# Constant multiplies on TensorE inside its waits, in a four-layer gated cross-attention network

**Profile.** How to read it: one execution, slowest core, us unless ns; L and a number is a source line. 1 busy time by engine, 2 the same in 40 slices (tenths; PEclk the granted TensorE clock), 3 DMA queues, 4 the chain that set the end, 5 groups by cost and what they waited for, 6 DMA issues and landing times.

```text
span 546.7 us, 6977 instructions
## 1 busy us (share of the span) xinstructions
PE 455.0 (83%) x2352; PEld 360.1 (66%) x2352; DVE 333.9 (61%) x829; ACT 242.2 (44%) x507; POOL 241.5 (44%) x196
## 2 busy tenths in 40 slices
PE   3765279999999979992799893997998889869787
PEld 2644168888878747781587672894776579737586
DVE  5787829554484466856444558577774630479963
ACT  1474136666667647520235333013554258434451
POOL 1197927677777830411387549014441000125430
PEclk9697659999999999955599997698999799989999
DMA  8500000000000073000000000002000000000001
GB/s 352 208 1 0 0 2 1 1 1 0 2 0 2 1 314 150 1 1 1 0 1 1 1 2 0 0 7 102 0 1 0 2 0 1 1 0 1 2 0 40
DMA packets 2195, 16.39 MB, mean 30 GB/s; under 512 B 368, under 2 KB 1008, under 8 KB 1264
## 3 DMA queue, kind: packets, MB, share of 16 engines
q1 hardware_dynamic: 2160, 15.94, 7.3%
HBM read 15.42 MB, written 0.52 MB: 29 GB/s over the span
## 4 chain that ended last, share of the span: by engine, by line
PE 45%; POOL 21%; DVE 20%; issue 9%; ACT 3%; DMA 1%; POOLq 0%; DVEq 0%; ACTq 0%
POOL rounded_scores L409 10%; POOL rounded_probsT L409 5%; PE banks L727 4%; PE banks L764 4%; PE banks L914 3%; PE banks L865 3%; PE banks L867 3%; PE banks L866 3%; PE banks L734 3%; DVE smax L1637 2%; DVE ln_h L1413 2%; DVE ln_stats L1397 2%; PE banks L957 2%; PE banks L965 2%; DVE in_first L1431 1%
## 5 line engine op out<-in xcount | busy, mean ns | idle before, releaser
L361 POOL TENSOR_TENSOR ln_rstd<-ln_var_eps,half_neg 128x2 f32<-128x2 f32 x32 | 22.6, 706 | 148.2 <-DVE ln_var_eps L1402 148.0
L1587 DVE TENSOR_TENSOR scores<-region,banks 128x512 f32<-128x512 f32 x64 | 43.8, 687 | 49.7 <-POOL rounded_scores L409 21.6
L1273 ACT ACTIVATE region<-banks 128x512 f32<-128x512 f32 x68 | 40.7, 598 | 52.1 <-PE banks L658 39.4
L409 POOL TENSOR_TENSOR rounded_scores<-scores,rounded_probsT 128x512 fp32r<-128x512 f32 x43 | 55.8, 1297 | 17.6 <-ACT rounded_probsT L1280 17.6
L1208 ACT ACTIVATE scores<-scores 128x512 f32<-128x512 f32 x48 | 30.3, 631 | 56.4 <-DVE scores L1638 33.2
L734 PEld LDWEIGHTS banks<-in_first,scores 128*128 128x128 f32 x192 | 23.9, 145 | 33.8 <-issue 14.3
L1280 ACT CAST rounded_probsT<-scores 128x512 fp32r<-128x512 f32 x64 | 39.3, 613 | 5.1 <-DVE scores L1587 5.0
L1431 DVE SCALAR_TENSOR_TENSOR in_first<-banks,tanh_gain,in_first 128x256 f32<-128x256 f32 x32 | 15.2, 476 | 42.0 <-PE banks L985 30.7
L1301 ACT CAST rounded_probsT<-scores 128x512 fp32r<-128x512 f32 x32 | 19.8, 620 | 43.3 <-PE banks L867 26.4
L734 PE MATMUL banks<-in_first,scores 128*128 128x128 f32 x192 | 30.4, 282 | 9.9 <-ACT scores L1208 5.5
L656 PE MATMUL banks<-rounded_probsT,rounded_w_high 128*128 128x512 f32 x68 | 27.8, 409 | 11.1 <-POOL rounded_probsT L409 10.7
(11 more groups left out here) (288 smaller groups left out, 1238.9 us busy)
## 6 DMA issues: line engine op xcount, KB each, us to landing
in_moe0a<-p_moe0a SPq DMA_DIRECT2D x1, 2176.0 KB, 12.0
in_moe0b<-p_moe0b SPq DMA_DIRECT2D x1, 2176.0 KB, 17.5
w_high<-p_mixw SPq DMA_DIRECT2D x1, 2080.0 KB, 8.0
in_moe0a<-p_moe2a SPq DMA_DIRECT2D x1, 2048.0 KB, 12.5
in_moe0b<-p_moe2b SPq DMA_DIRECT2D x1, 2048.0 KB, 17.8
w_high<-p_gqa SPq DMA_DIRECT2D x1, 1408.0 KB, 6.5
in_first<-p_first SPq DMA_DIRECT2D x1, 1228.0 KB, 5.4
in_attn<-p_attn SPq DMA_DIRECT2D x1, 993.0 KB, 7.3
```

The costliest lines, as they stand in the source:

```text
L409: tt(Hlo[i % 3], mid[:, i % 2, :], Hhi[i % 3].bitcast(F32), ALU.subtract).then_inc(sig["h_lo"], 1)
L1273: A(H1[:, i % 2, :], PS[:, 6 + i % 2, :], ACT.Gelu_apprx_tanh).then_inc(sig["h1"], 1)
L1587: tt(Hg[:, i % 2, :], H1[:, i % 2, :], PS[:, 4 + i % 2, :], ALU.mult).then_inc(sig["hg"], 1)
```

**Old kernel.**

- runs: 547.83, 551.68, 559.37 us; median 551.68
- profiled execution: 548.45 us, span 546.7 us
- TensorE busy: 455.0 us (83%), 2352 instructions
- VectorE busy: 333.9 us (61%)
- ScalarE busy: 242.2 us (44%)
- GpSimd busy: 241.5 us (44%)

**Task.**

```python
x = x + jnp.tanh(g_xattn[0]) * _L0_xattn_ref(_layernorm(x), ctx_1024, ...)   # 16 heads of 8, 64 keys
x = x + jnp.tanh(g_ffn[0])   * _L0_ffn_ref(_layernorm(x), ...)               # 64 experts, top 6, plus a shared one
x = x + jnp.tanh(g_xattn[1]) * _L1_xattn_ref(_layernorm(x), ctx_1024, ...)
x = x + jnp.tanh(g_ffn[1])   * _L1_ffn_ref(_layernorm(x), ...)               # 16 experts' q, k, v mixed by gates, attention
x = x + jnp.tanh(g_xattn[2]) * _L2_xattn_ref(_layernorm(x), ctx_1024, mask, ...)
x = x + jnp.tanh(g_ffn[2])   * _L2_ffn_ref(_layernorm(x), ...)               # 8 experts, top 2, capacity
x = x + jnp.tanh(g_xattn[3]) * _L3_xattn_ref(_layernorm(x), ctx_1024, ...)
x = x + jnp.tanh(g_ffn[3])   * _L3_ffn_ref(_layernorm(x), ...)               # gated MLP
```

**Change tried.** A helper `idle` multiplies the constant matrix `ones` by itself, n times, into a bank that nothing reads at that time. It is called in six places of TensorE's stream: nine times before the wait for the first load (the wait for the constants moves ahead of it), six times after the products of keys and values, four times ahead of each batch's wait for its softmax, three times after the first layer's loop and four times ahead of each transpose that follows, and 18 times in `mixture3` between the last router logits and the wait for the gates.

```diff
--- before.py
+++ after.py
@@ -460,6 +460,11 @@
                 a = 2 * b * P
                 return hT[:, a:a + 2 * P] if j is None else hT[:, a + j * P:a + (j + 1) * P]
 
+            def idle(place, n):
+
+                for k in range(n):
+                    mm(place, ones[:], ones[:], start=True, stop=True)
+
             def side_free(s, b):
 
                 n, q = (s * B + b + 2, s) if b < 2 else ((s + 1) * B + b - 2, s + 1)
@@ -509,13 +514,19 @@
             def got_hT(s, b):
                 pe.wait_ge(sig["hT"], s * B + b + 1)
 
+            def spare(k):
+
+                return bank(k)[:, 0:P]
+
             def setup_kv0():
+                pe.wait_ge(sig["consts"], 1)
+                idle(spare(0), 9)
                 pe.wait_ge(load["first"], 16)
-                pe.wait_ge(sig["consts"], 1)
                 for j in range(2):
                     o = bank(6 + j)[:, 0:2 * C]
                     mm(o, ones[:], row0[:, 1:3, :], start=True, stop=False)
                     mm(o, w("ctxT")[:, j * P:(j + 1) * P], w("wkv0"), start=False, stop=True).then_inc(sig["k0_mm"], 1)
+                idle(spare(0), 6)
                 for b in range(B):
 
                     pe.wait_ge(sig["k0_soft"], b // 2 + 1)
@@ -548,6 +559,7 @@
                 for i in range(B + 3):
                     if i < B:
                         b = i
+                        idle(spare(1), 4)
                         pe.wait_ge(sig["q0_soft"], b + 1)
 
                         if b >= 2:
@@ -570,7 +582,9 @@
                         o_transpose(0, i - 2)
                     if 3 <= i <= B + 2:
                         o_project(0, i - 3, w("wp0"), row0[:, 3, :])
+                idle(spare(3), 3)
                 for b in range(B):
+                    idle(spare(3), 4)
                     ln_T(1, b)
 
             def o_transpose(s, b):
@@ -841,6 +855,7 @@
             def mixture3():
                 pe.wait_ge(load["mixw"], 16)
                 logits(3, B - 1).then_inc(sig["l3_mm"], 1)
+                idle(spare(2), 18)
                 pe.wait_ge(sig["g3_set"], 1)
                 pe.wait_ge(sig["oT_set"], 2 * B)
                 for t in range(NT):
```

**Outcome.** Run time went up by 1.6%.

| | median | runs |
|---|---|---|
| before | 555.52 us | 547.83, 551.68, 559.37, 773.93 us |
| changed, first measurement | 558.46 us | 557.34, 558.36, 558.56, 559.63 us |
| changed, measured again | 550.49 us | 10 runs, 547.27 to 561.30 us |

In the first measurement the ratio to the kernel before is 1.0159, interval 1.0088 to 1.0229, with the runs at 559.37 and 773.93 us of the kernel before left out. The second measurement, with 19 runs of the kernel before beside it (median 551.27 us), gives 1.0012, interval 0.9973 to 1.0051. Both kernels have runs at 546 to 555 us and runs at 557 us or more; the ratios use the first kind where a kernel shows it, and all four runs of the first measurement were of the second kind. Of all 49 runs of the kernel before (the one at 773.93 us aside) 8 took 557 us or more; of the 14 of the changed kernel, 5.

The account below looks back on a forecast made before the run. TensorE was taken as seldom the bound where the change acts: it waits for the load, VectorE and ScalarE, or the gate chain. Terms -0.3 + 1.0 - 0.3 - 0.5 = -0.1 us gave 551.0 us, range 546.5 to 556.0.

Parts of the forecast that it names:

- the clock of all stages behind the change: Behind the mixture's gates: clock expected low again before the dense experts, no more gain; some 3 us if it holds.
- the first layer's 35 multiplies meet the half clock: First layer: 15 us of multiplies, waits hide about half, 8 us stay, 559 us; slower by over 2% had chance 0.04.
- The start: During the first load: nine multiplies fit into it, first matmuls may run at 2.4 GHz, gain 0.3 us.
- The first layer: Blocks of four overrun the waits between batches, 1 us on the path; four transposes at its end give 0.3 us back.
- The second layer's mixture: Wait for the gates: 18 multiplies take 7.9 us against 7.63 us; faster gate transposes gain about 0.5 us.

Follow-up runs that it names:

- the first four experiments: GpSimd delay on the kernel before, 555.45 us; first layer's and start's multiplies alone, 549.65 us; mixture's alone, ratio 0.9977; changed kernel without turns' multiplies, 548.93 to 560.55 us.

**Why the prediction was wrong.**

The prediction was 551.0 us, range 546.5 to 556.0 us, no change. The first measurement gave 557.34 to 559.63 us, outside the range. The same kernel measured again, ten times, had a median of 550.49 us (kernel before: 551.27 us), ratio 1.0012 with an interval of 0.9973 to 1.0051.

**The main cause of the measured outcome** is that TensorE's clock stood at half, 1.2 GHz, from 409 to 420 us and from 423 to 440 us, at the end of the third layer's cross-attention and in the router behind it, long after the last new multiply at 258 us. Until 407 us the changed kernel was 0.47 us behind the kernel before; at 430 us it was 8.25 us behind. The fall does not come with the change: in a second profile of the same changed kernel it is absent there (mean granted clock 0.97 over 11 us from the same work on, where the first has 0.53), and that span is 547.8 instead of 557.8 us, with 106 instead of 129 us at half clock. The kernel before has slower runs too, 8 of 49 at 557 us or more. Seven of these eight have their clock on record, a mean of 0.871 or 0.877 against 0.885 to 0.912 in the faster ones of the same two sessions; none of them was profiled, so where their clock fell is not shown.

**What goes with it** is where the work lies in time against the moments at which the clock changes. Eight profiles of seven kernels were ordered by the distance from an earlier fall of the clock to the same products: at 31.58 and 31.66 us the clock fell 2.5 us behind these products, at 31.86 us and more it held for some 12 us or longer. That is an order found in the profiles, and not shown by an experiment that moves the distance. An experiment does show that such shifts need no multiply: a kernel in which GpSimd alone started the first layer's experts 0.73 us later took 555.45 us against 550.23 us, ratio 1.0088 (1.0060 to 1.0115), and in its profile the clock was at half from 204 to 211 us, where the profile before has it at full, which cost 3.0 us. The Trainium skill, "TensorE: Matmul & The Clock Gate", section "What's actually happening", says that the gate's window is free-running and does not reset when the kernel starts. The traces agree: in both profiles of the changed kernel TensorE starts at 1.66 us and its first eighteen instructions take 4.21 us, and yet the first change of the clock comes at 6.56 us in one and at 6.82 us in the other.

**The step that failed** is a term that the sum put at nothing: the clock of all stages behind the change. I took it from the one profile of before, and looked for a slower end only where multiplies were added. In the profile of the first measurement the later stages cost 7.8 us between 407 and 430 us and 2.9 us more behind that, against 0.47 us for all that lies before them. The range had no place for this, though one of the three times on hand, 559.37 us, already lay outside it. The way to 559 us that was named, "the first layer's 35 multiplies meet the half clock", gives the measured time by luck: seven of them did meet it, in front of the turns (the transposes at the end of that layer), and this cost 1.4 us. That the second measurement is within 1 us of 551.0 us is no proof of the sum either, as its terms did not come out one by one.

**The start (nine multiplies during the first load): right.** Predicted 0.3 us, as VectorE waited only 0.34 us for the first products. Measured 0.32 us at 16.6 us, and 0.4 to 0.5 us in the four other profiles with the nine multiplies, though the products themselves ran at double pace.

**The first layer (multiplies ahead of each batch's softmax and around the turns): the term was mis-sized and is not fixed.** Predicted were +1.0 us inside the pipeline over the batches and -0.3 us at the transposes behind it. The pipeline lost nothing in any profile (the path was 0.9 us ahead at 26 and at 45 us in the first). The prediction had two blocks of four multiplies ahead of the transposes whose result the next product waits for. In the trace one block stands ahead of them (26.89 us) and the second behind them (27.11 us), inside the wait, of which 0.19 us was still left. The loss came at the turns, where I had expected a gain: the fourteen instructions there ran at half clock and took 2.99 us, and the path went from 0.9 us ahead to 0.5 us behind. In the second profile they took 2.15 us, and the path stayed 1.09 us ahead. With the 50 multiplies of the start and the first layer alone it was 1.78 us ahead.

**The second layer's mixture (18 multiplies in the wait for the gates): near in size, with a part left out.** Predicted 0.5 us from faster gate transposes, then the half clock again before the dense products and no more gain. Measured 0.43 us between 257.7 and 263.7 us in the changed kernel, and 0.42 to 0.44 us in each of the four other profiles with these multiplies; the clock fell again at 262.6 us. What I left out is that the next rise may come sooner: at 269.4 instead of 272.1 us it gave 1.3 us more, and a fall at 303.5 us took 1.6 us back. The kernel without the turns' multiplies shows the same two steps.

**What stays open:** why all four runs of the first measurement were of the slower kind, when only one of ten was later, and whether the 18 multiplies ahead of the gates make that kind more frequent. In the session with the first four experiments 9 of 20 runs with them took 557 us or more, against 2 of 43 without them; in the next session, on another chip, it was 1 of 20 against 5 of 19. The two profiles that fell at 409 us are also the only two in which the clock rose sooner against the work behind the gates and fell again at 303 us, and both have these multiplies. So a link by way of the mixture is possible; it was neither shown nor excluded.

**What to carry to other kernels.**

Where a trace shows the clock changing its level in many stages, the price of a small edit is not only what the edit does on its own stage: here a delay of 0.73 us on GpSimd cost some 5 us, and one and the same program had spans of 547.8 and 557.8 us. Judge such a change by the difference at the same instruction right behind the edit, in more than one profile, and by ten or more runs of each kernel; a median of four can be of one kind only. And if the times on hand already spread from 548 to 559 us, let the range of a prediction reach both ends. Multiplies that fill a wait are worth what the first needed product behind them gains on the path, here 0.3 and 0.43 us, not what the clock's digit shows; where they themselves run at half clock they can outlast the wait, as those at the turns did for 1.4 us.

**What the runs showed that was not expected.**

- TensorE fully busy can still fall to half clock: in the changed kernel's first profile it was busy 10.58 of the 11 us up to 409 us and 11.00 of the 11 us behind, and the clock fell at 409.3 us. In the 2.5 us before the fall it ran sixteen products of 128x18 and four transposes, and sixteen more of these products and transposes soon after it; the kernel before ran the same kinds at its fall at 234.6 us. But the kernel before also ran, within 408 to 420 us, the work at which the changed kernel's clock fell, busy 11.99 of 12 us, and its clock stayed at full.
- The record of the clock reads 1.00 from the start of every span, yet the nine first multiplies took 4.21 us for 18 instructions, 0.47 us a multiply, near the 0.43 us that one takes at half clock and twice the 0.22 us at full. The first change on record came at 6.56 us there, and as late as 27.8 us with the mixture's multiplies alone. Before it, durations tell more than the record.
- Two kinds of run with nothing between: the changed kernel without the 19 multiplies around the transposes at the end of the first layer had four runs at 548.93 to 550.60 us and six at 558.54 to 560.55 us.
